# A DLRM tower: nine tables kept in SBUF in place of eight, and gathered features turned in groups of 4, 3, 4, 3, 3

### What is the reference?

```python
def reference(dense_x, ids, tbl_0 ... tbl_25, W1, b1, W2, b2, W3):
    e = jnp.stack([tbl_f[ids[:, f]] for f in range(26)], axis=1)          # (2048, 26, 128)
    combined = jnp.concatenate([e, dense_x[:, None, :]], axis=1)          # (2048, 27, 128)
    interact = jnp.einsum('bfd,bgd->bfg', combined, combined)
    z = interact[:, TRIU_I, TRIU_J]                                       # 351 products
    h = jnp.concatenate([z, dense_x], axis=1)                             # (2048, 479)
    h = jnp.maximum(h @ W1 + b1, 0.0)                                     # 479 -> 512
    h = jnp.maximum(h @ W2 + b2, 0.0)                                     # 512 -> 256
    return h @ W3                                                         # 256 -> 1
```

### What was edited?

A ninth table, of 1250 rows in 10 chunks, is kept in SBUF, and 17 tables are gathered in place of 18. There are five pairs of kept tables, the last with one table, whose spread and look-up are 256 columns wide and not 512. The 17 gathered features are turned in groups of 4, 3, 4, 3, 3 (before: 4, 4, 4, 4, 2), and the order of ids, pairs and turns is laid out anew on PE, ACT and DVE. Three edits save SBUF: the integer ids land where their float form is written, so that the next load waits for the spreads of the half before; y is written over the first row of hid2; and the ids come in three DMAs in place of one. The split of the tables into high and low parts is spread otherwise over the first half.

```diff
@@ -23,7 +23,7 @@
 
 
 VROWS, SPRAYED = 125, 112
-CHUNKS = [8] * 8
+CHUNKS = [8] * 8 + [10]
 KEPT = len(CHUNKS)
 CHUNK_AT = [sum(CHUNKS[:n]) for n in range(KEPT + 1)]
 UNIT = 2
@@ -37,8 +37,10 @@
 SIZES = sorted(set(CHUNKS))
 ROW_NO_AT = {n: sum(SIZES[:i]) for i, n in enumerate(SIZES)}
 GATHERED = TABLES - KEPT
-GROUPS = [range(f, min(f + 4, GATHERED)) for f in range(0, GATHERED, 4)]
-TURNS = len(GROUPS)
+GROUP_SIZES = (4, 3, 4, 3, 3)
+TURNS = len(GROUP_SIZES)
+GROUPS = [range(sum(GROUP_SIZES[:n]), sum(GROUP_SIZES[:n + 1])) for n in range(TURNS)]
+TURN_OF = [n for n, group in enumerate(GROUPS) for f in group]
 ROWS = 14
 
 
@@ -60,18 +62,18 @@
 
 
 def feat_turns():
-    order = [("ids", 0, n) for n in range(PAIRS)]
+    order = [("ids", 0, n) for n in range(3)]
     for n in range(PAIRS):
-        order += [("pair", 0, n), ("tile", 0, n)]
-    order += [("tile", 0, PAIRS), ("ids", 1, 0), ("ids", 1, 1)]
+        order += [("pair", 0, n), ("tile", 0, n)] + [("ids", 0, n + 3)] * (n + 3 < PAIRS)
+    order += [("ids", 1, n) for n in range(3)]
     for t in range(1, TILES):
         h = t // 2
         if t % 2 == 0:
-            order += [("tile", t, 0), ("pair", h, 2), ("tile", t, 1), ("ids", h + 1, 0), ("tile", t, 2),
-                      ("ids", h + 1, 1), ("pair", h, 3), ("tile", t, 3), ("tile", t, 4)]
+            order += [("tile", t, 0), ("pair", h, 2), ("tile", t, 1), ("ids", h + 1, 0), ("tile", t, 2), ("pair", h, 3),
+                      ("ids", h + 1, 1), ("tile", t, 3), ("pair", h, 4), ("tile", t, 4), ("ids", h + 1, 2)]
         elif h + 1 < HALVES:
-            order += [("tile", t, 0), ("tile", t, 1), ("ids", h + 1, 2), ("tile", t, 2), ("pair", h + 1, 0),
-                      ("tile", t, 3), ("ids", h + 1, 3), ("pair", h + 1, 1), ("tile", t, 4)]
+            order += [("tile", t, 0), ("tile", t, 1), ("ids", h + 1, 3), ("tile", t, 2), ("pair", h + 1, 0),
+                      ("tile", t, 3), ("ids", h + 1, 4), ("pair", h + 1, 1), ("tile", t, 4)]
         else:
             order += [("tile", t, n) for n in range(TURNS)]
     return {x: n for n, x in enumerate(x for x in order if x[0] == "tile" or x[1] < HALVES)}
@@ -93,7 +95,7 @@
 def turns_before(t, f):
 
     x = GATHERED * t + f - ROWS
-    return 0 if x < 0 else TURNS * (x // GATHERED) + x % GATHERED // 4 + 1
+    return 0 if x < 0 else TURNS * (x // GATHERED) + TURN_OF[x % GATHERED] + 1
 
 
 def bass_dlrm_tower(nc, dense_t, ids_gathered, ids_kept, gathered, kept, w1, b1, w2, b2, w3, out):
@@ -120,8 +122,9 @@
         ids_now = sb("ids_now", [P, TILES, GATHERED], I32)
         rows = sb("rows", [P, ROWS, D])
 
-        ids_few = sb("ids_few", [PAIRS, 2, HALF], I32)
-        ids_few_no = sb("ids_few_no", [P, 2, HALF], F32R)
+        at = (nc.sbuf_base + 31) // 32 * 32
+        ids_few_no = ctx.enter_context(nc.sbuf_tensor("ids_few_no", [P, 2, HALF], F32R, align_bytes=32))
+        ids_few = nc.alloc_sbuf_tensor_at("ids_few", [PAIRS, 2, HALF], I32, offset=at)
         ids_all = sb("ids_all", [P, IDS, 2, HALF])
         hot = sb("hot", [P, HOTS, UNIT, HALF], F32R)
         dense = sb("dense", [P, HALF])
@@ -140,7 +143,8 @@
         hid1_hi = sb("hid1_hi", [P, HID1 // P, HALF], F32R)
         hid1_lo, hid1 = lo("hid1_lo", [P, HID1 // P, HALF])
         hid2 = sb("hid2", [P, HID2 // P, HALF])
-        y = sb("y", [1, HALF])
+
+        y = hid2[0:1, 0, :]
 
         ps_feat = [pb(f"ps_feat{i}", [P, 512]) for i in range(2)]
         ps_gram = [pb(f"ps_gram{i}", [P, BATCH, P]) for i in range(2)]
@@ -210,9 +214,15 @@
             def load_ids(h):
                 if h > 0:
 
-                    sp.wait_ge(ids_few_ready, h)
-                sp.dma_start(ids_few[:], ids_kept[:, h * HALF:(h + 1) * HALF].rearrange("(p k) s -> p k s", k=2)
+                    sp.wait_ge(ids_spread, PAIRS * h)
+                else:
+                    sp.wait_ge(constants_set, 2)
+                at = slice(h * HALF, (h + 1) * HALF)
+                sp.dma_start(ids_few[0:PAIRS - 1, :, :], ids_kept[0:KEPT - 1, at].rearrange("(p k) s -> p k s", k=2)
                              ).then_inc(ids_few_landed, 16)
+
+                for k in range(2):
+                    sp.dma_start(ids_few[PAIRS - 1:PAIRS, k, :], ids_kept[KEPT - 1:KEPT, at]).then_inc(ids_few_landed, 16)
 
             def load_dense(h):
                 if h > 0:
@@ -233,12 +243,12 @@
             for n in range(KEPT):
                 load_table(sp, n)
             load_dense(0)
-            load_ids(1)
             sp.dma_start(w1_sb[:], w1).then_inc(weights_landed, 16)
             sp.dma_start(w2_sb[:], w2.rearrange("(k p) m -> p k m", p=P)).then_inc(weights_landed, 16)
             sp.dma_start(w3_sb[:], w3).then_inc(biases_landed, 16)
             sp.dma_start(b1_sb[:], b1).then_inc(biases_landed, 16)
             sp.dma_start(b2_sb[:], b2).then_inc(biases_landed, 16)
+            load_ids(1)
             load_dense(1)
             for t in range(2, TILES + 2):
                 h = t // 2
@@ -290,8 +300,10 @@
                 if p == 0:
                     pe.wait_ge(ids_few_ready, h + 1)
                 bank_free(at)
-                nc.tensor.matmul(ps_feat[at % 2][:], ident_r[:, p:p + 1].broadcast_to([P, P]),
-                                 ids_few_no[:].rearrange("p k s -> p (k s)"), start=True, stop=True).then_inc(ids_spread, 1)
+                n = len(PAIR[p])
+                nc.tensor.matmul(ps_feat[at % 2][:, 0:HALF * n], ident_r[:, p:p + 1].broadcast_to([P, P]),
+                                 ids_few_no[:, 0:n, :].rearrange("p k s -> p (k s)"), start=True, stop=True
+                                 ).then_inc(ids_spread, 1)
 
             def look_up(h, p):
                 if h >= HALVES:
@@ -437,13 +449,15 @@
                 products(t - 1, 2)
                 spread_ids(h + 1, 0)
                 turn(t, 2)
+                look_up(h, 3)
                 products(t - 1, 3)
                 spread_ids(h + 1, 1)
-                look_up(h, 3)
                 turn(t, 3)
+                look_up(h, 4)
                 layer2(h - 2, 0)
                 turn(t, 4)
                 layer2(h - 2, 1)
+                spread_ids(h + 1, 2)
 
             def odd(t):
                 h = t // 2
@@ -453,14 +467,14 @@
                 layer3(h - 2)
                 products(t - 1, 2)
                 turn(t, 1)
-                spread_ids(h + 1, 2)
+                spread_ids(h + 1, 3)
                 products(t - 1, 3)
                 layer1(h - 1, 0)
                 turn(t, 2)
                 look_up(h + 1, 0)
                 layer1(h - 1, 1)
                 turn(t, 3)
-                spread_ids(h + 1, 3)
+                spread_ids(h + 1, 4)
                 layer1(h - 1, 2)
                 look_up(h + 1, 1)
                 turn(t, 4)
@@ -483,14 +497,15 @@
                 turn(t, 4)
 
             pe.wait_ge(ident_ready, 2)
-            for p in range(PAIRS):
+            for p in range(3):
                 spread_ids(0, p)
             for n in range(PAIRS):
                 look_up(0, n)
                 turn(0, n)
-            turn(0, PAIRS)
-            spread_ids(1, 0)
-            spread_ids(1, 1)
+                if n + 3 < PAIRS:
+                    spread_ids(0, n + 3)
+            for p in range(3):
+                spread_ids(1, p)
             odd(1)
             for t in range(2, TILES - 2, 2):
                 even(t)
@@ -549,12 +564,7 @@
             def number_ids(h):
                 if h >= HALVES:
                     return
-                if h == 0:
-
-                    act.wait_ge(constants_set, 2)
-                act.wait_ge(ids_few_landed, 16 * (h + 1))
-                if h > 0:
-                    act.wait_ge(ids_spread, PAIRS * h)
+                act.wait_ge(ids_few_landed, 16 * 3 * (h + 1))
                 copy(ids_few_no[0:PAIRS, :, :], ids_few[:]).then_inc(ids_few_ready, 1)
 
             def empty_ids(h, p):
@@ -565,7 +575,9 @@
                 if no >= IDS:
                     old = no - IDS
                     act.wait_ge(hot_built, units_before(old // PAIRS, PAIR[old % PAIRS].stop))
-                copy(ids_all[:, no % IDS, :, :].rearrange("p k s -> p (k s)"), ps_feat[at % 2][:]).then_inc(emptied, 1)
+                n = len(PAIR[p])
+                copy(ids_all[:, no % IDS, 0:n, :].rearrange("p k s -> p (k s)"), ps_feat[at % 2][:, 0:HALF * n]
+                     ).then_inc(emptied, 1)
 
             def unstage(t):
                 act.wait_ge(emptied, FEAT_AT["pair", t // 2, PAIRS - 1] + 1)
@@ -612,6 +624,8 @@
                     return
                 at = OUTS * h + HID1 // P + n
                 act.wait_ge(mlp_done, at + 1)
+                if n == 0 and h > 0:
+                    act.wait_ge(y_written, 16 * h)
                 nc.scalar.activation(hid2[:, n, :], mlp_bank(at)[:, 0:HALF], ACT.Relu,
                                      bias=b2_sb[:, n:n + 1]).then_inc(mlp_copied, 1)
 
@@ -620,11 +634,9 @@
                     return
```

(50 more changed lines are left out.)

### Where does the old version spend its time?

The page is one execution under the profiler, slowest core; times in us unless marked ns, Lnnn a source line. Parts: engine busy times, 40 slices in busy tenths (PEclk is TensorE's granted clock), DMA queues, the critical chain, the costliest instruction groups (busy, mean ns, idle before and its releaser), DMA issues.

```text
span 521.4 us, 8017 instructions
## 1 busy us (share of the span) xinstructions
PE 414.5 (79%) x2976; PEld 384.0 (74%) x2976; DVE 246.9 (47%) x715; ACT 231.8 (44%) x428; POOL 283.8 (54%) x297
## 2 busy tenths in 40 slices
PE   6596639486988969778697869889798869978787
PEld 4486638485888859767597759788697768978786
DVE  7383937333574246523463337642465417611332
ACT  3354415254453445336333435445364336335634
POOL 6556754656465754647446564566546565455110
PEclk9798959797997989989798988989798997987899
DMA  8921220122112221112111122122211222121100
GB/s 213 285 75 38 69 56 25 47 50 71 47 36 55 66 55 36 47 50 70 42 37 49 49 64 54 31 60 60 60 31 46 57 71 53 31 58 49 28 13 7
DMA packets 21488, 30.54 MB, mean 59 GB/s; under 512 B 6986, under 2 KB 15680, under 8 KB 21323
## 3 DMA queue, kind: packets, MB, share of 16 engines
q0 software_dynamic: 9312, 19.00, 14.1%
q1 hardware_dynamic: 11852, 10.83, 7.9%
q10 hardware_dynamic: 287, 0.21, 0.2%
HBM read 26.86 MB, written 0.01 MB: 52 GB/s over the span
## 4 chain that ended last, share of the span: by engine, by line
PE 45%; another core or an unknown queue 28%; ACT 19%; issue 7%; DMA 0%; ACTq 0%; DVE 0%
PE ps_gram L340 17%; PE ps_mlp L349 8%; ACT feat L531 6%; PE ps_feat L319 5%; PE ps_feat L321 5%; PE ps_feat L283 3%; ACT z L517 3%; ACT feat L574 2%; ACT feat L544 2%; PE ps_feat L316 2%; ACT ids_all L568 1%; PE ps_mlp L426 1%; PE ps_feat L293 1%; ACT stage L547 1%
## 5 line engine op out<-in xcount | busy, mean ns | idle before, releaser
L266 POOL DMA_INDIRECT rows<-in_tbl,ids_now x288 | 281.3, 977 | 202.5 <-issue 73.8
L766 DVE TENSOR_SCALAR hot<-ids_all,row_no 125x256 fp32r<-125x256 f32 x512 | 158.5, 376 | 71.8 <-remote 50.9
L319 PE MATMUL ps_feat<-hot,table_hi 125*128 125x256 f32 x480 | 131.8, 308 | 11.8 <-issue 9.9
L321 PE MATMUL ps_feat<-hot,table_lo 125*128 125x256 f32 x480 | 129.3, 303 | 9.2 <-issue 9.1
L340 PE MATMUL ps_gram<-feat 128*123 128x108 f32 x1024 | 128.5, 283 | 4.2 <-ACT feat L531 4.2
L340 PEld LDWEIGHTS ps_gram<-feat 128*123 128x123 f32 x1024 | 123.4, 198 | 8.5 <-ACT feat L531 5.3
L517 DVE COPY z<-ps_gram 27x208 f32<-27x208 f32 x128 | 46.9, 366 | 145.0 <-PE ps_gram L340 75.7
L319 PEld LDWEIGHTS ps_feat<-hot,table_hi 125*128 125x128 f32 x480 | 100.6, 210 | 15.4 <-issue 11.5
L321 PEld LDWEIGHTS ps_feat<-hot,table_lo 125*128 125x128 f32 x480 | 100.5, 209 | 12.3 <-issue 12.0
L544 ACT COPY feat<-ps_feat 128x256 f32<-128x256 f32 x32 | 19.4, 607 | 156.1 <-remote 119.6
L531 ACT COPY feat<-ps_feat 128x512 f32<-128x512 f32 (+1 forms) x80 | 77.0, 970 | 11.7 <-remote 10.7
(11 more groups left out here) (73 smaller groups left out, 333.5 us busy)
## 6 DMA issues: line engine op xcount, KB each, us to landing
rows<-in_tbl,ids_now POOLq DMA_INDIRECT x288
table_lo_before<-in_tbl SPq DMA_DIRECT2D x8, 448.0 KB
dense<-in_dense_t SPq DMA_DIRECT2D x8, 128.0 KB
w_lo_before<-in_w SPq DMA_DIRECT2D x1, 1024.0 KB
zp_lo_before<-in_dense_t SPq DMA_DIRECT2D x8, 128.0 KB
zp_lo_before<-z SPq DMA_DIRECT2D x15, 39.0 KB
zp_lo_before<-z SPq DMA_DIRECT2D x15, 36.0 KB
w_lo_before<-in_w SPq DMA_DIRECT2D x1, 512.0 KB
```

The source lines that it names most:

```text
L266: nc.gpsimd.indirect_dma_start(rows[:, row_at(t, f), :], None, gathered[f], bass.IndirectOffsetOnAxis(ap=ids_now[:, t, f:f + 1], axis=0),) ...
L319: nc.tensor.matmul(result, table_hi[:, CHUNK_AT[n] + ch, :], columns, start=first, stop=False)
L321: mm = nc.tensor.matmul(result, table_lo[:, CHUNK_AT[n] + ch, :], columns, start=False, stop=last)
L766: op = nc.vector.tensor_scalar(hot[0:VROWS, u % HOTS, c, :], ids[0:VROWS, k, :], row_no[0:VROWS, no + UNIT * i + c:no + UNIT * i + c + 1], ...
```

### How fast was the old version?

| | |
|---|---|
| median of 3 runs | 524.79 us (524.32 to 526.63) |
| profiled execution, its time | 523.56 us |
| its span | 521.4 us |
| PE busy | 414.5 us (79%) |
| DVE busy | 246.9 us (47%) |
| ACT busy | 231.8 us (44%) |
| POOL busy | 283.8 us (54%) |
| mean granted clock of PE | 0.901 |

### What was predicted before the run?

PE was taken to bound the steady part: look-up matmuls +37.6 us, spread +2.4, transposes -2.7 and small terms summed to +37, taken as +27 because PE's waits for ACT could swallow a part; forecast 552 us, range 530 to 563.

### Faster or slower?

Change in run time: -5.9%.

The change made the kernel faster: the ratio of the times after to before is 0.9411, 95% interval 0.9354 to 0.9468, about 31 us of 524.8. The profiled execution took 491.24 us, with a span of 489.4 us.

What follows compares the result with a forecast made beforehand.

Steps and rivals of the forecast that it cites:

- The price of a look-up matmul, 0.235 us: PE's look-up: 20 more matmuls a half at 0.235 us, read from semaphore times, 4.7 us a half, +37.6 us in all.
- PE bounds the steady part: Steady part: PE sets the time; a half takes about 60 us, its 36 gathers some 46, and POOL waits for PE's transposes.
- POOL's 20 us count as nothing: POOL's gathers: one table fewer saves 16 x 1.25 = 20 us, counted as nothing because POOL waits for PE already.
- DVE's 80 comparisons fall in idle time: DVE: 80 more comparisons of 0.31 to 0.38 us, 25 to 30 us in all, were to fall in its idle time.
- The way to the other side, about 515 us: Steady part: with PE's step 0.12 us and the span following rows' arrival, POOL's 20 us come off; chance of faster 0.12.

Runs made afterwards that it cites:

- the stages alone: A separate kernel of seven stages without the tower's work, 160 PE matmuls each; 19.9 us beside four gathers, 21.8 beside eight, 33.1 beside sixteen.

### Why was the prediction wrong?

It said 552 us and gave 0.82 to slower; the kernel became 5.9% faster.

The main cause of the gain: the gathered features are turned in groups of 4, 3, 4, 3, 3, which breaks POOL's gathers into shorter unbroken runs. With the grouping alone put back to 4, 4, 4, 4, 1 the kernel took 522.87 us, 1.2% more than the kernel before, which took 517.3 us beside it (interval 0.4 to 2.0%), so that the grouping is worth 7.0% (5.9% by the medians of all runs) and the rest of the change costs 1.2%. Why runs matter was measured apart: 160 matmuls that wait for nothing took 19.9 us beside four gathers without a pause, 21.8 beside eight and 33.1 beside sixteen. In a long run PE's semaphore increments reached their readers up to 5.2 us (eight gathers) and 15.1 us (sixteen) late, and then PE stood as well. The kernel before had 12 runs of 8 or 10 gathers in its steady part, the kernel after one run above 7 (of 11). That the shorter runs are how the grouping works is argued from these two findings; every run that changed the run lengths changed something else too.

Point by point:

- **The price of a look-up matmul, 0.235 us, "I trust the semaphores".** This step failed, and it carried the sum (+37.6 us). The 7.5 us from the look-up's start to ACT's copy were not 32 matmuls; in the records these are 0.12 us apart and end 3.5 us before the copy, and their increments were held. With 16 of the 20 new matmuls of a half left out the kernel took 490.48 us, a ratio of 0.948 (0.940 to 0.955) against 0.941 (0.935 to 0.947): no price that can be seen, though the granted clock, 0.923 against 0.944, may have taken a part of what was saved. At 0.12 us the term is 19.2 us and the forecast about 534 us, 9 above the kernel before; that is near the 1.2% (6 us) that the change costs without its grouping, and still on the wrong side of the result.
- **The grouping had no term.** The diff changes the groups, and the sum left that out. This is the step that put the forecast on the wrong side: it is worth 7.0%. It can go either way: the kernel before, with 18 features in groups of 4, 3, 4, 3, 4, has runs of 7 and 11 and took 616.9 us (517.3 beside it); with pauses that left no run above 8 it took 563.2 us (522.1 beside it).
- **"PE bounds the steady part."** Half right. POOL and DVE did wait for PE, but PE's own work did not fill its time. It stood in long runs of gathers, and its clock was low behind that (each fall came 9 to 20 us after the start of a run of 6 or more gathers): by the mean granted clock about 103 us of 521 at the lower level before (2 x (1 - 0.901) x 521.4) and 55 of 489 after. PE's busy time fell by 1.7 us with 152 matmuls more, and its idle time from 106.9 to 76.6 us.
- **POOL's 20 us count as nothing.** With 17 gathers and nine tables but the old grouping, the kernel was 1.2% slower than before. Whatever the fewer gathers gave, the rest of the change took; the two were not separated.
- **DVE's 80 comparisons fall in idle time.** Right as far as can be seen: DVE's busy time grew by 21 us, and leaving most of them out changed nothing seen. But DVE's share of the chain of work that ended last went from 0% to 6%, and PE waited for DVE for 6 us in all, where it had waited for 1.
- **The way to the other side, about 515 us,** took PE's true step of 0.12 us, which the records bear out, and saw the gain in the arrival of rows, which they don't: in neither trace do PE's waits name the rows' DMA. That it named a gain at all was for another reason than the one that came.

What stays open: why in the kernel before itself no pause helped (a wait for the rows of every group, of the first and last, or of the first took 541.6, 537.8 and 534.3 us against 517 to 524), beyond POOL's lost time and the long runs that remained; by what PE itself is stopped in a long run; and how the 7% divides between the run lengths and the moments at which groups are let go, since the grouping changes both together. Between the kernel after with its grouping put back and as it is, PE's busy time for the same matmuls fell by 13.8 us, with the clock up from 0.925 to 0.944, and its idle time by 18.6 us. Two kernels speak against run length as all of it. The one with groups of 4, 3, 4, 3, 4 and pauses has 13 runs of 8, about as many long runs as the kernel before, and is 7% slower. With a ring of 16 rows in the kernel before every turn lets one group go; 14 runs of 8 or 10 are left, and the time fell by 1.2% all the same (ratio 0.9877, 0.9775 to 0.9978).

### What carries over to other kernels?

Where another engine's reader seems to learn late of a matmul that its record shows as done, don't take the gap as the matmul's price; look at what POOL does in it. Let gathers from POOL beside a working PE go in short bursts, if that costs no wait for rows: work out from ring size and group sizes which turn lets each group go, and how many gathers that strings together, before changing either. A change of grouping is a change of schedule and needs its own term.

### What did the runs show of the hardware?

- Beside an unbroken run of indirect gathers (one every 1.25 us), increments by PE's matmuls reach their readers late from about 3.5 to 4.5 us into the run: by up to 1.1 us with 4 gathers, 5.2 with 8, 15.1 with 16. PE's 160 matmuls, which waited for nothing, took 1.9 us longer with 8 gathers than with 4 and 13.2 us longer with 16 (8.3 us of it more idle time, the rest longer matmuls, with the clock at 0.79). With a quarter of the increments it was as long. Nine DMAs issued by SP did nothing alone (a lag of 0.04 us, as without gathers) and made it worse beside 16 gathers (19.4 us).
- After a run the held increments come in a burst, 0.06 us apart: those of the look-up 0.6 to 2.9 us after the end of the run's last gather in the kernels before and after, those of the stages alone 1.8 us after 8 gathers and 3.1 us after 16 (4.1 with nine DMAs beside them).
- The Trainium skill ("SBUF — State Buffer", section "Who interferes with whom") says that a DMA never contends with a compute engine. Here PE stood in a stage in which nothing but gathers differed (33.1 us with 16 of them against 19.9 with 4). What was late was the increments; that SBUF's ports had a part in it no run here shows.
- In the stages with 16 gathers the granted clock was 0.77 to 0.79 and 1.00 in those with 0, 4 and 8; it fell to its lower level, 1.2 GHz, at 82.9 us, 3 us after PE had begun to stand, and was back at 96.6 us, behind the end of the run.
